# ScalarE writes the biased value beside the tanh in the int8 MLP, and VectorE makes one product in SBUF

**Profiler page.** How to read it: one execution, slowest core, us unless ns; L and a number is a source line. 1 busy time by engine, 2 the same in 40 slices (tenths; PEclk the granted TensorE clock), 3 DMA queues, 4 the chain that set the end, 5 groups by cost and what they waited for, 6 DMA issues and landing times. The chain is left out here.

```text
span 1896.4 us, 33923 instructions
## 1 busy us (share of the span) xinstructions
PE 1685.3 (89%) x12272; PEld 994.0 (52%) x12272; DVE 1499.7 (79%) x4003; ACT 848.3 (45%) x2043; POOL 335.5 (18%) x596
## 2 busy tenths in 40 slices
PE   0669778899999989999999989999999989997987
PEld 0326434655566545745566545745466545755644
DVE  8677778797889888887889788887889778787643
ACT  0265147243644366253653366253653357242341
POOL 0005003220221112220221202220221201320020
PEclk9989879899999989999999989999999989998998
DMA  5250402323221502223121503323022502200500
GB/s 188 38 74 15 54 13 42 41 35 45 38 36 30 59 13 46 47 35 45 30 36 30 67 13 46 47 35 45 22 35 39 67 13 35 47 2 1 79 2 11
DMA packets 76117, 75.67 MB, mean 40 GB/s; under 512 B 8559, under 2 KB 74399, under 8 KB 75935
## 3 DMA queue, kind: packets, MB, share of 16 engines
q1 hardware_dynamic: 63278, 60.92, 23.4%
q10 hardware_dynamic: 12672, 12.58, 2.1%
HBM read 17.77 MB, written 4.19 MB: 12 GB/s over the span
## 5 line engine op out<-in xcount | busy, mean ns | idle before, releaser
L852 PE MATMUL ps<-ST 111*128 111x256 bf16 (+7 forms) x1024 | 264.5, 318 | 53.4 <-ACT E L1192 35.0
L1192 ACT ACTIVATE E<-ps,NM 128x256 f32<-128x256 f32 (+3 forms) x512 | 258.2, 512 | 82.9 <-DVE NM L1530 55.5
L1523 DVE TENSOR_REDUCE BM<-ps 128x8 f32<-128x512 f32 (+2 forms) x384 | 227.9, 593 | 34.6 <-PE ps L853 32.5
L1574 DVE TENSOR_REDUCE TM<-ps 128x1 f32<-128x384 f32 (+3 forms) x384 | 210.3, 593 | 44.1 <-PE ps L853 43.4
L1769 POOL TENSOR_SCALAR_AFFINE_SELECT E<-E 128x512 f32<-128x512 f32 x128 | 81.8, 639 | 858.7 <-ACT E L1210 858.6
L1224 ACT ACTIVATE E<-ps 128x1024 f32<-128x1024 f32 (+3 forms) x256 | 170.1, 702 | 142.1 <-PE ps L957 83.5
L1779 POOL TENSOR_SCALAR_AFFINE_SELECT E<-E 128x256 f32<-128x256 f32 x256 | 125.5, 495 | 519.4 <-ACT E L1224 517.7
L853 PE MATMUL ps<-M,idb 128*128 128x128 bf16 x1024 | 209.1, 231 | 0.0
L852 PEld LDWEIGHTS ps<-ST 96*128 96x128 bf16 (+1 forms) x1024 | 103.5, 102 | 184.5 <-ACT E L1192 65.9
L1053 PE MATMUL ps<-WgT,hTB 128*128 128x352 f32 x512 | 165.4, 471 | 2.2 <-ACT hTB L1140 1.7
L1615 DVE RECIPROCAL rd<-ps 128x512 f32<-128x512 f32 x32 | 107.3, 3353 | 41.3 <-PE ps L943 22.0
(11 more groups left out here) (181 smaller groups left out, 3035.6 us busy)
## 6 DMA issues: line engine op xcount, KB each, us to landing
ST<-PT SPq DMA_DIRECT2D x384, 128.0 KB, 6.0
xn_keys<-in_x ACTq DMA_DIRECT2D x8, 512.0 KB, 3.9
xA<-in_x ACTq DMA_DIRECT2D x8, 512.0 KB, 3.8
out<-xC ACTq DMA_DIRECT2D x8, 512.0 KB, 2.9
ST<-MXT SPq DMA_DIRECT2D x192, 4.0 KB
E<-in_fc_q SPq DMA_DIRECT2D x2, 1024.0 KB
Wqkv<-in_wqkvT SPq DMA_DIRECT2D x2, 768.0 KB
mlp<-in_w_down SPq DMA_DIRECT2D x1, 704.0 KB, 6.9
```

Of the source, the lines that this page charges most:

```text
L852: pe.matmul(d, ST[0:K, 0, p, c * P:(c + 1) * P], ST[0:K, 1, p, 0:w], start=True, stop=False)
L1192: ins = act.activation(E[:, i % 4, jj, 0:w], slot(now, key)[:, n * T // 2:n * T // 2 + w], ACT.Exp, bias=NM[:, i % 4, jj:jj + 1], accum_ou ...
L1523: return bm, counted(dve.tensor_reduce(bm, d.rearrange("p a (g n) -> p a g n", n=SEG), X, ALU.max))
L1574: dve.tensor_reduce(TM[:, c, positions], d, X, ALU.max, negate=True).then_inc(frees(now, key), 1)
```

**Timings so far.**

- time, median of 3 executions: 1900.05 us (1897.18 to 1901.6)
- time of the profiled execution: 1898.12 us, span 1896.4 us
- TensorE matmul busy (PE): 1685.3 us, 89%
- VectorE busy (DVE): 1499.7 us, 79%
- ScalarE busy (ACT): 848.3 us, 45%
- GpSimd busy (POOL): 335.5 us, 18%
- mean granted TensorE clock: 0.958 of full speed

**Reference program.**

```python
h = (x - mu) * jax.lax.rsqrt(var + EPS) * ln_gamma + ln_beta
hf = h.reshape(-1, H)                       # H = 256
w1 = _dequant(fc1_q, fc1_scales, G)         # 256 x 1024
y = hf @ w1 + fc1_bias
y = jax.nn.silu(y)
w2 = _dequant(fc2_q, fc2_scales, G)         # 1024 x 256
z = y @ w2 + fc2_bias
return residual + 0.5 * z.reshape(residual.shape)
```

**Modification.** The bank is now read twice by ScalarE: once for the tanh into `ty`, and once for the value with its bias (Identity) straight into `yT`, which frees the bank. VectorE makes one product (ty + 1) * yT in place, from SBUF alone. The next-but-one tanh waits for that product, since it writes the same `ty` buffer, and the second product on TensorE waits for a signal of it in place of the banks. In the plan the steps and their estimated durations change accordingly; the offsets of the streams stay.

```diff
--- before.py
+++ after.py
@@ -302,11 +302,11 @@
         self.add("ACT", "fc", ("h3T",), 1.4, [("PE", ("h3T",))], frees=("h3T",))
         for m in range(8):
             self.add("PE", "fc", ("y", m), 1.75, [("ACT", ("h3T",))], 1)
-            self.add("ACT", "fc", ("ty", m), 0.58, [("PE", ("y", m)), ("DVE", ("y", m - 2, 1))])
-            self.add("DVE", "fc", ("y", m, 0), 0.35, [("ACT", ("ty", m))])
-            self.add("DVE", "fc", ("y", m, 1), 0.68, [("DVE", ("y", m, 0))], frees=("y", m))
+            self.add("ACT", "fc", ("ty", m), 0.6, [("PE", ("y", m)), ("DVE", ("y", m - 2))])
+            self.add("ACT", "fc", ("yb", m), 0.6, frees=("y", m))
+            self.add("DVE", "fc", ("y", m), 0.7, [("ACT", ("yb", m))])
         for c in range(NC):
-            self.add("PE", "fc", ("z", c), 3.5, [("DVE", ("y", 7, 1))], 1)
+            self.add("PE", "fc", ("z", c), 3.5, [("DVE", ("y", 7))], 1)
             self.add("DVE", "fc", ("z", c, 0), 0.36, [("PE", ("z", c))], frees=("z", c))
             self.add("DVE", "fc", ("z", c, 1), 0.34, [("DVE", ("z", c, 0))])
         self.add("ACT", "store", ("store",), 0.4, [("DVE", ("z", NC - 1, 1))], late=4.0)
@@ -651,7 +651,7 @@
         tanh_ready = Signal("tanh_ready", 4, 2)
         hq_ready = Signal("quantised_ready", 4, 2)
         ln4_ready = Signal("mlp_input_normed", 1, 4)
-        ty_ready = Signal("mlp_tanh_ready", 8, 4)
+        y_activated = Signal("mlp_activated", 8, 4)
         x0_loaded = Signal("next_x_loaded", 16, 0)
 
         n_loads = {}
@@ -1086,7 +1086,9 @@
                         for c in range(NC):
                             key = ("z", c)
                             yield key
-                            start_group(key, [("y", 6), ("y", 7)] if c == 0 else [])
+                            if c == 0:
+                                pe.wait_ge(*y_activated.at(now, 8))
+                            start_group(key)
                             for m in range(8):
                                 mm = pe.matmul(slot(now, key)[:, 0:D], yT[:, m, c * P:(c + 1) * P], w2[:, m, :], start=(m == 0), stop=(m == 7))
                             full(mm)
@@ -1293,9 +1295,10 @@
                             wait_filled(key)
                             if m >= 2:
 
-                                act.wait_ge(*read_out(now, ("y", m - 2)))
-                            act.activation(ty[:, m % 2, :], slot(now, key)[:, 0:T], ACT.Tanh,
-                                           scale=0.5, bias=b1h[:, m:m + 1]).then_inc(ty_ready.sem, 1)
+                                act.wait_ge(*y_activated.at(now, m - 1))
+                            act.activation(ty[:, m % 2, :], slot(now, key)[:, 0:T], ACT.Tanh, scale=0.5, bias=b1h[:, m:m + 1])
+                            yield ("yb", m)
+                            act.activation(yT[:, m, :], slot(now, key)[:, 0:T], ACT.Identity, bias=b1[:, m:m + 1]).then_inc(frees(now, key), 1)
 
                     def store():
                         yield ("store",)
@@ -1698,12 +1701,10 @@
                     def fc_layers():
                         for m in range(8):
 
-                            key = ("y", m)
-                            yield ("y", m, 0)
-                            dve.wait_ge(*ty_ready.at(now, m + 1))
-                            yield from linked(dve.tensor_scalar(ty[:, m % 2, :], ty[:, m % 2, :], 1.0, None, ALU.add), ("y", m, 1))
-                            dve.scalar_tensor_tensor(yT[:, m, :], slot(now, key)[:, 0:T], b1[:, m:m + 1], ty[:, m % 2, :],
-                                                     ALU.add, ALU.mult).then_inc(frees(now, key), 1)
+                            yield ("y", m)
+                            dve.wait_ge(*read_out(now, ("y", m)))
+                            dve.scalar_tensor_tensor(yT[:, m, :], ty[:, m % 2, :], 1.0, yT[:, m, :], ALU.add, ALU.mult)\
+                                .then_inc(y_activated.sem, 1)
                         for c in range(NC):
                             key = ("z", c)
                             yield ("z", c, 0)
```

**Predicted.** The prediction took TensorE to set the pace in the overlapping turns, with VectorE and ScalarE also near full. Its terms, about -12 us returned and +16 us for delayed exponentials, gave +4 us and 1904 us, between 1884 and 1930.

**After the run.** The kernel now needs 0.89% more time.

The changed kernel takes 1915.85 us (median; 1914.92 to 1918.26), the kernel before 1899.12 us beside it. The ratio is 1.0089, with a 95% interval of 1.0072 to 1.0107: slower by 0.9%, some 16.7 us. The profiled execution has a span of 1912.8 us.

A forecast was written before the change was run, and what follows sets the result against it.

The forecast's parts named there:

- Slower, at 1904 us, in a range of 1884 to 1930: Whole kernel: 1904 us predicted, between 1884 and 1930, with chances 0.49 slower, 0.15 within 0.2%, 0.36 faster by over 0.2%.
- the forecast's plus sign: Whole kernel: the terms sum to about -12 + 16 = +4 us, so slower.
- TensorE sets the pace, so little of VectorE's relief is on the path: Turns with all stages overlapping: VectorE sheds 26.9 us, 3.4 a turn; at most 18 us could return, 12 in the sum.
- ScalarE's extra passes push the exponentials back, +16 us: Overlapping turns: 64 copies add 43.9 us, 5.5 a turn, delaying exponentials 2 to 4 us a turn; +16 us in the sum.
- The new order can go either way: All turns: replanning every engine's order with hand-set priorities kept moves bank hand-overs, either way; no size given.
- The product from SBUF stays at 747 ns: VectorE's product in the int8 MLP: stays near 747 ns, since a sum of two such SBUF tiles takes 749.
- The last turn loses 0.3 us: Last turn, int8 MLP alone: the chain swaps a 421 ns addition for a 686 ns pass, costing 0.3 us.

**Why the prediction had the direction right and the sizes wrong.**

The main cause of the measured 16.7 us is the order of the work, which the program's planner made anew from the changed steps, bank hand-overs included. With the changed operations put into the order of the kernel before, the time is that of before: 1900.19 against 1899.37 us, ratio 1.0005 (0.9995 to 1.0015). And with the old operations untouched, moving one planned duration from 0.58 to 0.60 us costs as much as the whole change: 1915.55 against 1896.48 us.

- **Slower, at 1904 us, in a range of 1884 to 1930.** It was slower, at 1915.85. The predicted rise was 4 to 5 us and the measured one 16.7. That the direction came out right is luck: the forecast's plus sign came from ScalarE's extra passes outweighing VectorE's relief, and neither of the two did what was forecast.
- **TensorE sets the pace, so little of VectorE's relief is on the path.** Right, and more so than was said. The prediction let 12 us come back. With the changed operations in the old order VectorE lost 24 us of busy time, TensorE's waits for it (row weights, and banks that the product freed) fell by 4.6 us, from 17.1 to 12.5, and the time did not fall (0.8 us more, within its interval). This term was mis-sized: at most 4.6 us, and none of it in the time, where 12 were forecast.
- **ScalarE's extra passes push the exponentials back, +16 us.** Mis-sized as well. The copies took 685 ns each as estimated, 43.9 us in all, but in the old order TensorE's waits for exponentials rose by 0.3 us, from 31.6 to 31.9. In the changed kernel they are 38.9 us, and with the old operations and one planned duration moved 36.8; so it is a new order that pushed the exponentials back, and not the passes. These two wrong terms nearly cancelled: +4 us were forecast, and the operations measured about 1, within the noise.
- **The new order can go either way.** This is the step that failed: the reordering was named and given no price, and it was nearly the whole result. It shows best in the one turn of the pipeline that has no next sequence to begin. There eight matmuls of the int8 MLP moved from in front of the attention scores that wait for a DMA (it brings the row maxima) to behind them. TensorE then sat idle for 4.23 us, where it had been 0.68, and the granted clock fell to the lower level behind the idle time, so that four matmuls took 3.67 us in place of 1.91. That turn went from 206.9 to 215.3 us; with its old order put back, and the changed operations kept, the eight matmuls ran in the gap again, the turn took 207.2 us and the kernel 1911.2 us, 4.65 under the changed kernel. The Trainium skill, page "TensorE: Matmul & The Clock Gate", section "Step-by-step: what each phase is for", says that matmuls stay in program order and that only weight loads are pulled ahead. The trace agrees: the eight matmuls ran only behind the scores, when the 4.23 us were over.
- **The planner gave a sign of the price.** The offsets in the streams' priorities (`EARLIER` in the program) were set by hand beside one set of planned durations. The planner's own length of a full turn (one with all stages at work), known before any run, was 213.3 us before and 215.1 with the changed steps, an estimated 9 us more over the five full turns; with one and with two planned durations moved by 0.02 us it was 215.8 and 216.3. The measured means are 214.9, 215.8, 218.2 and 217.3: not in proportion, but the sign is right each time.
- **The product from SBUF stays at 747 ns.** It fell to 690 ns. The prediction read the mean of another line, 749 ns for a sum of two SBUF tiles; the median of that line is 688 ns and two of its sixteen took 1030 and 1346 ns, so the mean misled. The Trainium skill, page "VectorE: DVE Perf Modes", section "The TRN2 errata — SBUF-src ops pay a fixed extra latency per instruction", gives VectorE a fixed part of 58 cycles with an SBUF source and 120 with a PSUM one, an estimated 65 ns apart at its 0.96 GHz. The trace agrees roughly with this difference, at 57 ns.
- **The last turn loses 0.3 us.** It was 2.7 us longer (45.1 and 47.8 us). But it took 47.6 and 47.7 us too with the old operations, in the runs where only planned durations were moved, which leave the last turn as it was. So this is not shown to come from the change.

What stays open is where the rest of the order's cost lies. Putting the old order back everywhere gave 15.7 us by the medians (1915.85 to 1900.19), in that one turn alone 4.65. The traces show 4.4 us more in the five full turns: 2.7 of it is TensorE's busy time for the same matmuls, the rest is spread over short waits (the longest one for an exponential went from 1.1 to 1.5 us), and no run took them apart. A new set of offsets for the changed operations was not tried.

**What to carry to other kernels.**

Where a program plans its own order, a change of a step is two changes, of the operations and of the order everywhere; test them apart by putting the new operations into the old order, before judging either. In this kernel, whose TensorE is busy 88 to 89% of the span, moving one or two planned durations by 0.02 us cost 1.0 and 0.6%, with every operation as it was; so a change of the steps calls for a look at the hand-set offsets too, and a comparison with a plan merely nudged tells how much of a difference is the plan's. Relief of an engine that does not set the pace (24 us of VectorE's time here) was worth nothing in the old order.

**What the runs showed of the hardware.**

Two reads of one PSUM bank by ScalarE, the tanh (L1299) and right behind it the copy with the bias (L1301), overlap in part. ScalarE's timeline in the last turn of the changed kernel (start us, us):

```profile
1877.91 0.69 ACT L1299 ACTIVATE mlp<-ps,b1h 128x512 f32<-128x512 f32 x1 [3.87 <-PE ps L1084]
1878.49 0.68 ACT L1301 ACTIVATE mlp<-ps,b 128x512 f32<-128x512 f32 x1
```

The copy starts 0.58 us after the tanh though each takes 0.68 to 0.69 us, so a pair holds ScalarE for about 1.27 us rather than 1.37.

The same last turn differed by 2.5 us between executions. It took 45.1 us in the kernel before, and 47.6 us in the run in which only one planned duration was moved, whose last turn has the same operations in the same order (us, busy PE, PEld, DVE, ACT, POOL; granted clock, DMA, GB/s):

```profile
1864.10:1911.70 47.60, 34.28 (x104) 21.76 (x104) 17.73 (x49) 6.94 (x10) 0.00 (x0) 0.86 0.03 11
```

TensorE's busy time there is 34.28 us for the same 104 matmuls that took 31.66 in the kernel before; no run here tells what made the difference.
